# Two attention and feed-forward layers on eight cores: order of the router's stage, of the second way out of attention, and a few PSUM banks

## The edit

In the first layer, key block 3 goes to bank 0 and the first tokens to bank 2, and their transposes wait for one key block, not two. In the router's stage, the four products `fused` of layer 1 become two `fused_pair`, which alternate the two row halves of the array and write two banks; two matmuls nobody reads are put ahead of the logits; the key blocks 1 to 3 stand behind the up products 1 to 3, not 0 to 2; the third value block stands behind the transpose of the expert weights and the spreads; VectorE and ScalarE follow, with the normalisation of the second pair ahead of the first low parts, the first key block's low part inside the router's chain, and the first low part of the hidden values behind the copy of the expert weights. In the second attention layer, key block 7 stands behind two value blocks, in bank 0, and its low part behind item 1's maxima. In the second way out, tokens, queries, keys, scores and softmax of the first pair each stand earlier, `f1_hidden_T(0)` stands ahead of the last half projection, and one matmul nobody reads is left of six. In `f1`, up products 3 and 7 stand ahead of down products 0 and 4. The diff is cut; what is left out defines the bank of the last projection and drops `fused` on TensorE.

```diff
 HI8 = H // 2
-KEYS_AT = (2, 0, 4, 2, 4, 6, 4, 0)
+KEYS_AT = (2, 0, 4, 0, 4, 6, 4, 0)
 WQ_BANK = ((0, 7), (0, 1))
 WK_BANK = ((2, 6), (2, 3))
-TOK_BANK = ((0, 7), (6, 7))
+TOK_BANK = ((2, 7), (6, 7))
 ITEMS = 2 * NB
...
 KEYS_IN_ROUTER = {1: 8, 3: 12}
-KEYS1_BANK = (5, 2, 5, 2, 0, 4, 2, 4)
+KEYS1_BANK = (5, 2, 5, 2, 0, 4, 2, 0)
 LAG0 = 3
...
 def attended_on_act(L, j):
-    return j < 2 if L == 0 else j != ITEMS - 2
+    return L == 1 or j < 2
 def second_half(b):
...
                         last.then_inc((K["wqT_psum"], K["wkT_psum"])[s], 1)
-            def fused_pair(half, b):
-                pe.wait_ge(K["wqT_sb"], half + 1)
-                pe.wait_ge(K["wkT_sb"], half + 1)
+            def fused_pair(L, half, b):
+                pe.wait_ge(K["wqT_sb"], 2 * L + half + 1)
+                pe.wait_ge(K["wkT_sb"], 2 * L + half + 1)
                 for i in range(HALF):
...
                     if j == 0:
-                        pe.wait_ge(K["kp_lo"], (NCH - 1, 2 * NCH)[L])
+                        pe.wait_ge(K["kp_lo"], (NCH - 1, 2 * NCH - 2)[L])
                     if odd:
...
                     projected(L, 2, (0,))
+                if (L, k) == (1, 6):
+                    projected(1, 1)
                 if 2 <= k < ITEMS + 2:
                     attended(L, k - 2)
                 for b in WO_SLOTS.get(k, ()):
-                    projected(L, b, (1,) if b == 2 else (0, 1))
+                    if (L, k) != (1, 6):
+                        projected(L, b, (1,) if b == 2 else (0, 1))
                 fill(k, False)
...
                 if k == 9:
-                    fused(1, 0, 0)
+                    fused_pair(1, 0, 0)
                 if k == 8:
...
                 else:
-                    pe.wait_ge(K["kp_lo"], 8 + 6)
+                    pe.wait_ge(X[1]["sub"], 1)
                 keys(1, p, KEYS1_BANK[p])
             def f0():
                 f0_tokens_T(0)
-                fused(1, 1, 1)
-                fused(1, 2, 2)
+                fused_pair(1, 1, 2)
                 keys_ahead(0)
                 f0_tokens_T(1)
-                fused(1, 3, 3)
+                pe.wait_ge(F["xT_sb"], 1)
+                keep_clock(2, 4)
                 f0_logits()
                 for i in range(CF - 1):
                     f0_up(i)
-                    if i < 3:
-                        keys_ahead(i + 1)
+                    if 0 < i < 4:
+                        keys_ahead(i)
                 pe.wait_ge(K["kp_lo"], 8 + 3)
                 for n in range(2):
                     values(1, n, values_bank(1, n))
-                pe.wait_ge(F["relu"], CF - 1)
-                values(1, 2, values_bank(1, 2))
                 f0_weight_T()
...
                 f0_spread(CS + 1)
+                pe.wait_ge(F["relu"], CF - 1)
+                values(1, 2, values_bank(1, 2))
                 for i in range(CS):
...
             def x1_fill(k, ahead):
                 if k == 0 and ahead:
-                    keys_behind(7)
                     pe.wait_ge(X[1]["xnT_lo"], 1)
                     values(1, 6, values_bank(1, 6))
                     values(1, 7, values_bank(1, 7))
+                    keys_behind(7)
                 if k == 2 and ahead:
...
                     pe.wait_ge(X[1]["sub"], 1)
-                    keep_clock(3, 0)
+                    keep_clock(3, 4)
                 if ahead:
                     if k == 8:
-                        f1_tokens_T(0)
+                        f1_qk(0)
                         projected(1, 2, (0,))
+                        f1_scores(0)
                     return
...
                     T.transpose(bank(7, P, P, 2 * P), bv1[:], ident[:]).then_inc(M["t_psum"], 1)
-                if k == 8:
-                    f1_qk(0)
-                    f1_v(0)
+                if k == 7:
+                    f1_tokens_T(0)
             def batches(pr):
...
             def f1_start():
                 weights_T(1, ITEMS - 1)
-                f1_scores(0)
-                attended(1, ITEMS - 1)
+                f1_v(0)
                 projected(1, 2, (1,))
                 f1_weights_T(0)
+                attended(1, ITEMS - 1)
+                f1_attended(0)
                 projected(1, 3, (0,))
-                f1_attended(0)
+                f1_hidden_T(0)
                 projected(1, 3, (1,))
-                f1_hidden_T(0)
-                keep_f1_clock(6)
+                keep_f1_clock(1)
             def keep_f1_clock(n):
...
                 f1_up(1)
+                f1_up(2)
                 f1_tokens_T(1)
-                f1_up(2)
+                f1_up(3)
+                f1_down(0)
                 f1_qk(1)
-                f1_down(0)
                 f1_v(1)
-                f1_up(3)
                 f1_scores(1)
...
                 f1_hidden_T(1)
+                f1_up(7)
                 f1_down(4)
-                f1_up(7)
                 f1_down(5)
...
             context_T()
-            fused_pair(0, 4)
+            fused_pair(0, 0, 4)
             warm(5)
...
             keys(0, 2, KEYS_AT[2])
+            pe.wait_ge(K["kp_lo"], 1)
+            tokens_T(0, 0)
             pe.wait_ge(K["kp_lo"], 2)
-            tokens_T(0, 0)
             keys(0, 3, KEYS_AT[3])
-            fused_pair(1, 6)
+            fused_pair(0, 1, 6)
             for k in range(ITEMS + 2):
...
                     weights_T(0, 0)
-                if (L, k) == (1, 1):
-                    weights_T(1, 0, (0,))
+                if (L, k) == (1, 6):
+                    exps(L, k)
                 if 2 <= k < ITEMS + 2 and attended_on_act(L, k - 2):
...
                     values(0, VALUES[0][2, False], 7)
-                if k < ITEMS:
+                if k < ITEMS and (L, k) != (1, 6):
                     exps(L, k)
                 if (L, k) == (1, 1):
-                    weights_T(1, 0, (1,))
+                    weights_T(1, 0)
                 after_exp(k)
...
                 fused(1, 2, 2)
+                fused(1, 3, 3)
                 f0_tokens(1)
                 keys_ahead(0)
-                fused(1, 3, 3)
                 f0_sigmoids()
                 for i in range(CF - 1):
                     f0_relu(i)
-                    if i < 3:
-                        keys_ahead(i + 1)
+                    if 0 < i < 4:
+                        keys_ahead(i)
                     if i not in SQ_ON_POOL:
...
             def x1_before(k):
                 if k == 0:
                     act.wait_ge(F["x_upd"], NPAIR)
+                    w_hi(0)
+                    values(1, 6, values_bank(1, 6))
                 if k == 2:
...
                     S_.copy(vo1[:], bank(7, P, 2 * P)).then_inc(M["t_sb"], 1)
-                if k < ITEMS - 1:
+                if 0 < k < ITEMS - 1:
                     w_hi(k)
+                if k == 7:
+                    f1_tokens(0)
+                if k == 8:
+                    f1_tokens_sb(0)
+                    f1_queries(0)
+                    f1_exps(0)
             def x1_after(k):
                 if k == 0:
+                    values(1, 7, values_bank(1, 7))
                     keys(1, 7, KEYS1_BANK[7])
-                    values(1, 6, values_bank(1, 6))
-                    values(1, 7, values_bank(1, 7))
-                if k == 8:
-                    f1_tokens(0)
-                    w_hi(7)
-                    f1_tokens_sb(0)
-                    f1_queries(0)
             def f1_tokens(pr):
...
             def f1_start():
+                w_hi(7)
                 weights_T(1, ITEMS - 1)
+                f1_weights_T(0)
                 w_hi(8)
-                f1_exps(0)
                 attended(1, ITEMS - 1)
                 w_hi(9)
-                f1_weights_T(0)
                 f1_hidden(0)
                 f1_hidden_sb(0)
             def f1():
                 f1_relu(0)
-                f1_tokens(1)
                 f1_hi(0)
                 f1_relu(1)
+                f1_tokens(1)
+                f1_relu(2)
+                f1_gate_exps(0)
                 f1_tokens_sb(1)
-                f1_gate_exps(0)
-                f1_relu(2)
                 f1_queries(1)
...
                         keys_lo(0, p, KEYS_AT[p])
-                if (L, k) == (1, 1):
-                    keys_lo(1, 7, KEYS1_BANK[7])
+                if (L, k) == (1, 7):
+                    normalise(3, 0)
                 if k < ITEMS:
...
                 fused_lo(1, 0, 0)
+                normalise(1, 1)
                 f0_tokens_lo(0)
-                normalise(1, 1)
                 fused_lo(1, 1, 1)
+                f0_tokens_lo(1)
                 fused_lo(1, 2, 2)
-                f0_tokens_lo(1)
                 fused_lo(1, 3, 3)
...
                     V.tensor_tensor(hl0[:, i % RING0S], hidden0(i), hh0[:, i % RING0S].bitcast(F32), ALU.subtract).then_inc(F["h_lo_dve"], 1)
-                next_keys()
                 router(next_keys)
-                low(0)
                 dve.wait_ge(F["cwT_psum"], 1)
```

(37 more changed lines are left out.)

## The computation

```python
# x: (32, 128, 128), ctx_768: (32, 77, 96); every product is in float32 accuracy
x = x + xattn(layernorm(x), ctx_768, L0...)   # 16 heads of 64; softmax over 77 keys
x = x + moe(layernorm(x), L0...)              # router: sigmoid, groups, top 4 of 16 experts of 64,
                                              # relu(x @ up)^2 @ down, plus a shared expert of 256
x = x + xattn(layernorm(x), ctx_768, L1...)
n = layernorm(x)                              # second way out: self-attention, then 8 experts of 512
n = n + softmax((n@Wq+bq) @ (n@Wk+bk).T / sqrt(128)) @ (n@Wv+bv) @ Wo + bo
g = softmax(n @ Wg + bg)
x = x + n + sum_e g[e] * (relu(n @ W1[e] + b1[e]) @ W2[e] + b2[e])
```

## The kernel as it stood

| | before |
|---|---|
| time, median of 3 (lowest to highest) | 203.54 us (202.86 to 221.4) |
| profiled execution: its time, the span of its slowest core | 203.95 us, 202.1 us |
| spans of the eight cores | 200.8 to 202.1 us |
| granted TensorE clock, mean per core | 0.997 to 1.0 |
| TensorE matmuls busy | 191.8 us (95%) |
| VectorE, ScalarE, GpSimd busy | 153.2 us (76%), 131.7 us (65%), 74.2 us (37%) |

### Its profile

One profiled execution on the slowest core, in us unless ns is written; L12 is line 12 of the kernel. 1 busy time (PEld: TensorE's weight loads), 2 busy tenths in 40 slices (PEclk: granted clock), 3 DMA queues, 4 the chain that ended last, 5 costly groups with the idle time before them and its releaser, 6 DMA issues.

```text
span 202.1 us, 3863 instructions; the slowest of 8 cores (200.8 to 202.1 us)
## 1 busy us (share of the span) xinstructions
PE 191.8 (95%) x1372; PEld 156.5 (77%) x1372; DVE 153.2 (76%) x325; ACT 131.7 (65%) x254; POOL 74.2 (37%) x95
## 2 busy tenths in 40 slices
PE   7798999999999998999999999999999999999994
PEld 2476867789989895665876889888898979887773
DVE  0177898687784899887788786774587888999984
ACT  2157787665570679684758886566399789966630
POOL 0010285255240103544409977585200015432220
PEclk9999999999999999999999999999999999999998
DMA  5987585000023000000033302303403008200001
GB/s 86 228 191 179 111 230 152 0 2 5 0 104 107 0 3 0 0 0 2 9 74 110 101 28 81 103 6 104 107 0 100 10 8 214 94 0 2 0 0 52
DMA packets 16565, 13.15 MB, mean 65 GB/s; under 512 B 3625, under 2 KB 14451, under 8 KB 16419
## 3 DMA queue, kind: packets, MB, share of 16 engines
q1 hardware_dynamic: 16547, 12.91, 24.5%
HBM read 12.63 MB, written 0.28 MB: 64 GB/s over the span
## 4 chain that ended last, share of the span: by engine, by line
PE 71%; DVE 12%; ACT 7%; DMA 3%; issue 2%; POOL 1%; SPq 1%; DVEq 0%
PE banks L80 15%; PE banks L81 12%; PE banks L82 12%; PE banks L590 7%; PE banks L560 7%; PE banks L540 6%; DMA ctx_raw<-in_ctx 3%; PE banks L484 2%; DVE kp_l L1532 1%; PE banks L651 1%; ACT x_prob L1123 1%; DVE x_prob L1482 1%; DVE f_w_l L1698 1%; DVE x_mx L1475 1%; ACT kp_h L1114 1%
## 5 line engine op out<-in xcount | busy, mean ns | idle before, releaser
L1921 POOL TENSOR_TENSOR x_prob<-x_prob,x_ri 128x308 f32<-128x308 f32 x32 | 21.7, 699 | 27.7 <-DVE x_ri L1490 27.6
L1341 ACT ACTIVATE f_h<-banks,f_cols 128x256 f32<-128x256 f32 (+1 forms) x48 | 24.5, 547 | 6.6 <-PE banks L82 5.4
L1777 DVE TENSOR_TENSOR f_hl<-f_h,f_hh 128x512 fp32r<-128x512 f32 x32 | 22.7, 721 | 2.7 <-ACT f_hh L1348 2.1
L2006 POOL TENSOR_TENSOR f_acc<-f_acc,f_part 128x256 f32<-128x256 f32 (+1 forms) x10 | 11.4, 1138 | 34.8 <-ACT f_acc L1394 19.1
L80 PE MATMUL banks<-f_hh,f_w_h 128*128 128x256 f32 (+1 forms) x58 | 20.5, 353 | 1.0 <-POOL f_hl L1953 0.4
L1129 ACT COPY x_pT<-banks 77x512 f32<-77x512 f32 x32 | 17.2, 581 | 6.6 <-PE banks L540 6.4
L80 PE MATMUL banks<-xh,f_w_h 128*128 128x256 f32 (+1 forms) x58 | 20.3, 351 | 0.6 <-ACT f_h L1207 0.4
L81 PE MATMUL banks<-xl,f_w_h 128*128 128x256 f32 (+1 forms) x58 | 19.3, 333 | 0.0
L81 PE MATMUL banks<-f_hl,f_w_h 128*128 128x256 f32 (+1 forms) x58 | 19.3, 332 | 0.0
L82 PE MATMUL banks<-f_hh,f_w_l 128*128 128x256 f32 (+1 forms) x58 | 19.2, 331 | 0.0
L82 PE MATMUL banks<-xh,f_w_l 128*128 128x256 f32 (+1 forms) x58 | 19.2, 331 | 0.0
(11 more groups left out here) (235 smaller groups left out, 489.6 us busy)
## 6 DMA issues: line engine op xcount, KB each, us to landing
raw<-in_L_ffn_W SPq DMA_DIRECT2D x8, 512.0 KB, 4.7
wo<-in_L_xattn_Wo SPq DMA_DIRECT2D x2, 512.0 KB, 8.6
f_gb<-gates_by_expert SPq DMA_DIRECT2D x2, 512.0 KB, 5.8
f_gb<-gates_by_expert SPq DMA_DIRECT2D x1, 1024.0 KB, 8.9
raw<-in_L_xattn_Wv SPq DMA_DIRECT2D x2, 384.0 KB, 6.2
raw<-in_L_xattn_Wq SPq DMA_DIRECT2D x2, 256.0 KB, 6.4
f_h<-in_L_ffn_up_w SPq DMA_DIRECT2D x1, 512.0 KB, 10.4
f_h<-in_L_ffn_down_w SPq DMA_DIRECT2D x1, 512.0 KB, 7.5
```

The costliest lines, as they stand in the source:

```text
L1341: last = S_.activation(h1[:, s % RING1, hs], bank(s % 2, P, hs.stop - hs.start, hs.start), ACT.Relu, bias=cols[:, c:c + 1])
L1777: V.tensor_tensor(hl1[:, b], h1[:, b], hh1[:, b].bitcast(F32), ALU.subtract).then_inc(M["h_lo"], 1)
L1921: G.tensor_tensor(prob[:, j % 3, hs], prob[:, j % 3, hs], ri[:, j % 2, hs].unsqueeze(2).broadcast_to([P, HALF, NK]), ALU.mult).then_inc(X[ ...
```

## A guess before measuring

TensorE, busy 95% of the span, was taken to bound the kernel where the change acts. Gains of 1.5 + 0.9 + 0.3 = 2.7 us off 203.54 us gave 200.8 us, range 199.0 to 202.7 us.

## On the chip

Run time went down by 0.55%.

The changed kernel takes 202.37 us (median), the kernel before 203.51 us in the same comparison: a ratio of 0.9945, 95% interval 0.9927 to 0.9963. It is 1.1 us faster; 2.7 us were forecast.

A forecast was written before the change was run, and what follows sets the result against it.

The forecast's parts named there:

- the router's stage: Layer 1's router: pairing four products, less two new unread matmuls, and earlier ScalarE and VectorE chains; 1.5 us gained.
- the second way out: Ahead of the experts: five of six unread matmuls go (1.35 us), won only as far as the low part comes earlier; 0.9 us.
- the small moves: First tokens' bank, last key block and two up products: only small waits touched, together about 0.3 us gained.
- the four unpaired products: Layer 1 products in the router, put at about 4.2 us; as two alternating pairs about 2.2 us, so about 2.0 us go.
- the two matmuls that nobody reads: New matmuls ahead of the router's logits, charged as TensorE work of 2 x 0.27 us given back.
- The other side: Strongest way to be not faster: reordered ScalarE and VectorE stall in slot 7 and the router; two 1.5 us stalls give 203.8 us.
- The stall feared in slot 7: Slot 7, where the normalisation now stands ahead of item 7's maxima: one of two feared stalls of 1.5 us.

## Review

### Why the forecast had the direction and not the size

**Main cause of the measured outcome.** The kernel got 1.1 us faster mainly because the first pair's chain of self-attention ahead of the experts (tokens, scores, softmax, hidden tokens, their low part) was put earlier, so that the experts' first up product starts 1.5 us sooner: 28.0 us behind the transposes of the bias rows (in slot 3 of the second attention) where it was 29.5. The low part that it waits for ends at 27.86 us there, 29.36 before, and the product starts 0.10 us behind it in both kernels. Five of six matmuls that nobody reads had to go with it. Neither does it alone: with five dropped from the kernel before, the first up product stayed where it was (79.04 us after the router's start against 79.05) and TensorE waited 1.1 us; with six put back into the changed kernel, it came only 0.3 us sooner in its stretch than in the kernel before (29.1 us against 29.5), and the kernel took 203.66 us against 203.5 before the change. The router's stage adds 0.5 us and the start 0.16. Given back are 0.70 us in the experts' stage (first up product to bias product) and 0.3 us behind the router.

Against the 2.7 us of the forecast, the router's stage is 1.0 us short, the second way out 0.6 over, the experts' stage, which had no term of its own, takes 0.7, and the small moves are nearly 0.5 short.

**The router's stage, forecast 1.5 us, measured 0.5.** This is the step that failed first. It took TensorE for the limit (busy 95%) and counted its freed work as time of the stage. Even that sum was wrong: the four unpaired products were put at 4.2 us, but the lengths of their rows (1.11 + 1.63 + 1.11) add up to 3.85 us and the start-to-start times in the trace (1.04 + 1.56 + 1.04) to 3.6, so the pairs freed 1.5 us, not 2.0. And the two matmuls that nobody reads were charged 0.54 us; with them taken out the stage ended where it did (31.43 us) and the kernel's last product moved by 0.15 us at most, since they stand where TensorE would wait 0.55 us for ScalarE's copy of the tokens. The time that is left isn't TensorE's: with nothing but the pairs put into the old order, the stage ended 0.5 us earlier, as early as with the whole new order. Of the 1.5 us freed, only 0.7 were left when the logits started (4.58 us after the router's start, 5.27 before), as TensorE then waits 0.46 us for ScalarE's copy of the tokens, which the last unpaired product had covered. The reordering of VectorE and ScalarE made the expert weights' spread start 1.2 us earlier (18.77 us after the stage's start, 19.95 before), but from there to the output transposes TensorE took 12.66 us where it had taken 11.98. 0.7 us of the earlier start came from moving one value block behind the spread (with the pairs alone it started at 19.47 us), and that block now stands among the later products: work moved past a border, not work saved.

**The second way out, forecast 0.9 us, measured 1.5 and then -0.7.** The mechanism was right, that the five matmuls had covered a wait and that only an earlier low part makes them a gain; the size was too small by 0.6 us. What had no term is the next stage. The two together give 0.8 us, near the 0.9 forecast; that is luck, as the loss wasn't foreseen. The second pair is updated and normalised only behind the last half projection, which now ends just ahead of the first up product. By VectorE's rows on core 5 its last update starts 0.04 us ahead of that product instead of 1.50 us. With up products 3 and 7 put back behind the down products, TensorE waits 0.68 us for these tokens, and the stretch is 0.91 us longer than before. The new order avoids that wait, but its scores stand right behind the products that feed their keys, with no up product between, and wait 0.48 us for ScalarE's copy of the keys; the stretch is 0.70 us longer. With six matmuls again, where the tokens are in time, this wait stays (0.49 us) and the stretch is still 0.63 us longer than in the kernel before. So 0.07 us of the new order's loss go with the missing matmuls, and 0.63 with the changes that stay when they are back; the wait for the keys is the largest part of it in the trace. Whether the old order with six matmuls would lose nothing behind the changed second way out isn't shown.

**The small moves, forecast 0.3 us gained, measured about nothing.** The first layer's part, up to the router's start, came 0.16 us shorter; the first tokens' bank and wait are the main change there, and no run took them alone. Key block 7 behind the value blocks, with the order around it, cost 0.3 us: with it put back the wait of 0.85 us for its low part is gone and the last product comes 0.29 us earlier. The two up products ahead of down products saved 0.2 us against the old order, with one unread matmul in both.

**The other side.** The stall feared in slot 7 didn't come, but the key blocks moved behind later up products did bring a wait, of 0.30 us, in the router.

### What to carry to other kernels

When an engine is 95% busy, work taken off it is worth at most what the next chain allows: look for the copy or the low part that ends just ahead of the following instruction, and price the change by that end. Here 1.5 us of freed work gave 0.5. A filler matmul costs nothing while it stands in a wait; taking it out becomes a gain only when the chain that the wait is for is shortened. Then look at the stage behind: inputs that the filler had given time can be late (0.68 us here), and a product put right behind the one that feeds its copy waits for that copy (0.48 us). Before taking a filler out, look at the granted clock of every core, since the slowest core makes the time.

### What the runs showed of the hardware

- Alternating the two row halves: 16 matmuls of 64 rows and 128 columns took 1.05 us from first to next row's start, 8 unpaired ones 1.04, so the same products take half the time. The Trainium skill, "TensorEngine Tiling (Array Packing)", section "Theoretical Speedup", gives a speedup of up to 2x where the small dimension is 64 or less; the trace agrees, with 2.0.
- After a wait of 0.46 us behind the transposes of the tokens, the granted clock fell to 0.50, the lower of its two levels (1.2 of 2.4 GHz), on two of eight cores in one execution, and 1.4 us were lost on each. On one of them TensorE had been busy for 1.54 of the last 2 us. The other six cores had the same wait and kept 1.00, and in the kernel before with one unread matmul instead of six all eight cores kept 1.00 through a wait of 1.1 us. The Trainium skill, "TensorE: Matmul & The Clock Gate", section "What's actually happening", says that a gate passes a share of the clock by how busy TensorE has been; the trace agrees only in part, as the clock fell behind a stretch with a wait, but on two cores of eight with the same wait.
- A row's length hides waits: a matmul of 512 columns that follows another is 0.39 us long and starts 0.23 us behind it, so a gap of up to 0.16 us between starts leaves "busy" unbroken.
